# An attention and expert block: first V product in two pieces, unit work of VectorE spread over steps, tables loaded early, first rows in four transfers

## The diff under test

The rows of the first block come in four transfers of 128 rows each, and VectorE waits for each by itself. ScalarE runs a one-column Sqrt, Silu and Exp on a scratch column ahead of the first real one, so that the table load stands there, and its copies of a block's two column halves are placed around the next block's normalization; the store of the normalized rows comes after both. TensorE's products with W_v and the router go by column halves, around the transposes of the next block. The first scores of attention stand ahead of the last down projection. In the first step of a unit the V product is made in pieces of 128 and 384 columns with scores in between. VectorE's join, invert, split and turn of a unit stand behind the low maxima of steps 0, 1, 2 and 3, instead of all in step 0.

```diff
-            for k in range(2 * B):
+            for j in range(TB):
+                sp.dma_start(xs[:, j, :], xt[:, j, :]).then_inc(x_first[j], 16)
+            for k in range(1, 2 * B):
...
-            def copy_columns(k):
-                for c in range(C):
-                    act.wait_ge(tr_ready, C * k + c + 1)
-                    act.activation(xn_t[k][:, c, :], tr_ps[c], ACT.Copy).then_inc(xn_t_ready, 1)
+            def copy_columns(k, c):
+                act.wait_ge(tr_ready, C * k + c + 1)
+                act.activation(xn_t[k][:, c, :], tr_ps[c], ACT.Copy).then_inc(xn_t_ready, 1)
+
+            def store_normed(k):
                 act.wait_ge(xn_ready, 2 * (k + 1))
                 act.dma_start(xn_d[k * TB * P:(k + 1) * TB * P, :].rearrange("(t p) d -> p t d", p=P),
                               xn[:, k * TB:(k + 1) * TB, :]).then_inc(xn_stored, 16)
 
             act.wait_ge(pool_made, 7)
+
+            act.activation(std[1][:, 0:1], eps[:, 0:1], ACT.Sqrt)
             for k in range(2 * B):
                 act.wait_ge(stats_ready, k + 1)
                 act.activation(std[k % 2][:, :], mean_var[k % 2][:, :, 1], ACT.Sqrt, bias=eps[:, 0:1]).then_inc(std_ready, 1)
+                if k:
+                    copy_columns(k - 1, 0)
                 act.wait_ge(shift_ready, k + 1)
...
                 if k:
-                    copy_columns(k - 1)
-            copy_columns(2 * B - 1)
+                    copy_columns(k - 1, 1)
+                    store_normed(k - 1)
+            for c in range(C):
+                copy_columns(2 * B - 1, c)
+            store_normed(2 * B - 1)
             act.wait_ge(diff_ready, 1)
             act.activation(gate_t[:, 1, :], gate_t[:, 0, :], ACT.Exp).then_inc(gate_exp, 1)
+            act.activation(std[1][:, 0:1], eps[:, 0:1], ACT.Silu)
...
                 expert(t, t % 2, last=t == SLOTS - 1, beside=shared_with(t))
...
+                if t == SLOTS - 1:
+                    act.activation(std[1][:, 0:1], eps[:, 0:1], ACT.Exp)
...
                     for k in range(STEPS):
-                        if k == 0 and not begun:
-                            join_maxima(u + 1, 1 - h)
                         take_a(u + 2, h, k)
                         if k == STEPS - 2 and p == h and not begun:
                             turn_back(g - 1 + h, 1 - h)
                         take_high(u + 2, h, k)
+                        take_low(u + 2, h, k)
                         if k == 0 and not begun:
+                            join_maxima(u + 1, 1 - h)
+                        if k == 1 and not begun:
                             invert_sums(u - 1)
+                        if k == 2 and not begun:
                             split_maxima(u + 1, 1 - h)
-                        take_low(u + 2, h, k)
-                        if k == 0:
+                        if k == (0 if begun else 3):
                             turn_maxima(u + 1, 1 - h)
...
+            def values_logits(k, c):
+                pe.wait_ge(xn_t_ready, C * k + c + 1)
+                for j in range(TB):
+                    last = mm(vr_ps[k][:, j * P:(j + 1) * P], xn_t[k][:, c, j * P:(j + 1) * P], wvr[:, c, :],
+                              start=(c == 0 and j == 0), stop=(c == C - 1), skip_group_check=True)
+                if c == C - 1:
+                    last.then_inc(vr_ready, 1)
+
             for k in range(2 * B):
+                values_logits(k, 0)
                 if k < 2 * B - 1:
                     columns(k + 1)
-                pe.wait_ge(xn_t_ready, C * (k + 1))
...
+                values_logits(k, 1)
...
-            down(SLOTS - 1, (SLOTS - 1) % 4, last_y_ps)
...
-            def values_behind(q, kv, p, s, u, score):
+            def values_first(q, kv, p, s, u, score):
 
                 scores(q, kv, p, 1, s + 1, 1, None, (0,))
                 score_high(*score)
+                if u % 2 == 0:
+                    pe.wait_ge(v_staged, u // 2 + 1)
+                values(p, 0, s, u, slice(0, P))
                 score_low(*score)
                 scores(q, kv, p, 1, s + 1, 1, None, (1,))
-                if u % 2 == 0:
-                    pe.wait_ge(v_staged, u // 2 + 1)
-                values(p, 0, s, u)
+                values(p, 0, s, u, slice(P, HALF))
...
             scores(0, 0, 0, 0, None, 0)
+            down(SLOTS - 1, (SLOTS - 1) % 4, last_y_ps)
             pe.wait_ge(y_copied, SLOTS)
             scores(0, 0, 0, 0, None, 1)
```

More of the change, by code:

```diff
@@ L230, in build @@
         x_loaded = [sem(f"x_loaded{k}") for k in range(4)]
+        x_first = [sem(f"x_first{j}") for j in range(TB)]
         small_loaded = sem("small_loaded")
@@ L796, in _ @@
                     N_LN = 2
-                    dve.wait_ge(x_loaded[k], 16)
+                    if k:
+                        dve.wait_ge(x_loaded[k], 16)
                     if k >= 2:
@@ L800, in _ @@
                     for j in range(1 if k >= 2 else 0, TB):
+                        if k == 0:
+                            dve.wait_ge(x_first[j], 16)
                         last = nc.vector.bn_stats(stats[h][:, j, :], xs[:, t0 + j, :])
@@ L1428, in group @@
                             if kt == 0:
-                                values_behind(2 * p + h, h, p, s, u, (u + 2, ahead, 1 - p, kt))
+                                values_first(2 * p + h, h, p, s, u, (u + 2, ahead, 1 - p, kt))
                             else:
```

## The computation

```python
xn = _layernorm(x)                                  # x: (2, 1024, 256), no scale, no shift
x = x + attn(xn, W_q, W_k, W_v, W_o) + ffn(xn, Wr, Wg, Wu, Wd)

# attn: 16 heads of 16, 4 key/value heads, rotary positions, no mask
scores = jnp.einsum('bhqd,bhkd->bhqk', Qr, Kr) / HEAD_DIM ** 0.5
weights = jax.nn.softmax(scores, axis=-1)
out = jnp.einsum('bhqk,bhkd->bhqd', weights, V_rep)
return out.transpose(0, 2, 1, 3).reshape(b, s, d) @ W_o

# ffn: 8 experts, each token goes to its best 2
topk_logits, selected = jax.lax.top_k(router_logits, 2)
for e in range(8):
    w_e = jnp.where(selected == e, router_probs, 0.0).sum(axis=-1, keepdims=True)
    g = jnp.clip(jax.nn.silu(xn @ Wg[e]), -7.0, 7.0)
    out = out + ((g * (xn @ Wu[e])) @ Wd[e]) * w_e
```

## The kernel as it stood

| what | value |
|---|---|
| time, median of 3 runs | 502.69 us (502.63 to 502.95) |
| profiled execution, its time and its span | 502.98 us, span 501.0 us |
| busy share of the span: PE, ACT, DVE, POOL | 98%, 81%, 74%, 34% |
| chain that ended last: PE, ACT, DVE, DMA | 94%, 3%, 2%, 1% |
| granted TensorE clock | full in all slices |
| PE L1237 waits for the gain copy ACT L730, from 190 us on | 2.8 us in all, 13 times |
| PE L1237 of the unit boundary at 253 us starts | 253.98 us |
| ACT L730 waits for the score PE L1222, from 190 us on | 2.4 us in all, 13 times, 0.2 us at most |
| ACT L730 and L779 between 190 and 495 us | 598 ns and 1024 ns each |

### Its profile

How to read it: one execution, slowest core, us unless ns; L and a number is a source line. 1 busy time by engine, 2 the same in 40 slices (tenths; PEclk the granted TensorE clock), 3 DMA queues, 4 the chain that set the end, 5 groups by cost and what they waited for, 6 DMA issues and landing times.

```text
span 501.0 us, 10995 instructions
## 1 busy us (share of the span) xinstructions
PE 490.3 (98%) x3952; PEld 266.8 (53%) x3952; DVE 371.2 (74%) x870; ACT 407.4 (81%) x551; POOL 172.3 (34%) x214
## 2 busy tenths in 40 slices
PE   7999999999999999999999999999999999999997
PEld 7836999888888633433333334333333343334433
DVE  4683867977876578788888887888888888883113
ACT  2646766666665699999999999999999999997682
POOL 5007677544521002241551426523444225400000
PEclk9999999999999999999999999999999999999999
DMA  8992467755473122123133025013223212001101
GB/s 287 370 311 62 113 206 234 208 170 157 127 208 88 65 71 81 43 60 94 44 89 101 24 71 143 24 48 103 67 63 92 81 44 65 23 3 33 43 33 63
DMA packets 41428, 52.76 MB, mean 105 GB/s; under 512 B 9792, under 2 KB 27584, under 8 KB 41376
## 3 DMA queue, kind: packets, MB, share of 16 engines
q1 hardware_dynamic: 29152, 34.36, 22.9%
q0 software_dynamic: 3408, 9.31, 7.2%
q10 hardware_dynamic: 8816, 8.40, 5.0%
HBM read 36.18 MB, written 15.60 MB: 103 GB/s over the span
## 4 chain that ended last, share of the span: by engine, by line
PE 94%; ACT 3%; DVE 2%; DMA 1%; issue 0%; ACTq 0%
PE bank L1351 28%; PE bank L1341 16%; PE bank L1281 14%; PE bank L1220 9%; PE bank L1291 7%; PE bank L1237 5%; PE bank L1396 3%; PE bank L1181 3%; PE bank L1273 2%; PE bank L1259 2%; ACT xn_t L730 2%; PE bank L1337 2%; PE bank L1170 1%; DMA xs<-in_L_attn_x 1%; PE bank L1185 1%; PE bank L1155 1%
## 5 line engine op out<-in xcount | busy, mean ns | idle before, releaser
L779 ACT ACTIVATE big<-bank 128x1024 f32<-128x1024 f32 x256 | 247.9, 1024 | 10.1 <-PE bank L1341 10.1
L1351 PE MATMUL bank<-big,v_st 128*32 128x384 f32 (+2 forms) x1696 | 154.3, 436 | 0.0
L1341 PE MATMUL bank<-qs,kb 64*128 64x512 f32 x512 | 134.3, 420 | 0.7 <-ACT big L779 0.7
L991 DVE TENSOR_REDUCE mx<-bank 128x1 f32<-128x512 f32 x128 | 87.9, 687 | 29.0 <-PE bank L1230 24.6
L986 DVE TENSOR_REDUCE mx<-bank 128x1 f32<-128x512 f32 x128 | 87.8, 686 | 15.7 <-PE bank L1222 13.2
L730 ACT ACTIVATE xn_t<-bank 128x512 f32<-128x512 f32 x128 | 76.5, 598 | 21.9 <-PE bank L1259 14.4
L997 DVE CUSTOM_DVE_ANT_0 xn_t<-bank,xn_t 128x512 f32<-128x512 f32 x128 | 87.2, 681 | 0.0
L1341 PEld LDWEIGHTS bank<-qs,kb 64*128 64x128 f32 x512 | 63.9, 184 | 34.0 <-issue 16.7
L1281 PE MATMUL bank<-xn,work 128*128 128x128 f32 x624 | 76.0, 275 | 0.0
L1281 PEld LDWEIGHTS bank<-xn,work 128*128 128x128 f32 x624 | 72.9, 192 | 0.6 <-issue 0.5
L1351 PEld LDWEIGHTS bank<-big,v_st 128*32 128x32 f32 x1696 | 33.4, 108 | 69.2 <-issue 35.9
(11 more groups left out here) (149 smaller groups left out, 533.7 us busy)
## 6 DMA issues: line engine op xcount, KB each, us to landing
qs<-q_hl SPq DMA_DIRECT2D x64, 128.0 KB, 2.8
rows_out<-xn ACTq DMA_DIRECT2D x37, 128.0 KB, 3.0
ka<-k_hl SPq DMA_DIRECT2D x64, 64.0 KB
kb<-k_hl SPq DMA_DIRECT2D x64, 64.0 KB
xs<-in_L_attn_x SPq DMA_DIRECT2D x4, 512.0 KB, 6.3
big<-in_L_ffn_Wg SPq DMA_DIRECT2D x16, 128.0 KB, 6.6
big<-in_L_ffn_Wu SPq DMA_DIRECT2D x16, 128.0 KB, 6.7
big<-in_L_ffn_Wd SPq DMA_DIRECT2D x16, 128.0 KB, 6.5
```

Of the source, the lines that this page charges most:

```text
L779: act.activation(probs[kt % 2][:, 2 * j:2 * j + 2, :].rearrange("p r q -> p (r q)"), st_ps[j][:, :], ACT.Exp, scale=1.0 / math.sqrt(HD)).t ...
L991: nc.vector.reduce_max(mx[h][:, STEPS + k, 1:2], max_bank(v, i), axis=X_AXIS).then_inc(mx_taken, 1)
L1341: last = mm(out[i], kb[p][half[i], kt // QT, keys], qs[q][half[i], j, :], start=False, stop=True, skip_group_check=kt > 0)
L1351: last = mm(o_ps[32 * r:32 * (r + 1), columns], v_st[p][:, key_block(kt), :], probs[kt % 2][:, r, columns], start=(kt == 0 and columns.sta ...
```

## A guess before measuring

TensorE was taken to set the pace until attention, then ScalarE's exponentials, delayed by TensorE around units' first steps. 502.7 - 0.2 - 0.3 + 0.7 = 502.9 us, likeliest 502.6; range 500.8 to 504.0 us; faster 0.30, same 0.54, slower 0.16.

## Measured

About level: a run takes 0.26% more time than it did.

The changed kernel takes 504.23 us (median of 15 runs, 503.72 to 504.74) against 502.87 us (502.63 to 503.44) for the kernel before in the same comparison. The ratio is 1.0026, with a 95% interval from 1.0018 to 1.0034: slower by 0.9 to 1.7 us. The forecast was 502.6 us, with 504.0 us as its upper bound.

A forecast was written before the change was run, and what follows sets the result against it.

The forecast's parts named there:

- The piece would not fill the wait: Fourteen attention units: VectorE's transpose frees the first V piece's output bank at 253.83 us, gain copy releases TensorE at 253.98; nothing fills the wait.
- The split costs 0.15 us: V product of a unit's first step: two pieces take 0.36 + 0.78 us for 0.99 us, 0.15 us more.
- Less 0.1 us started sooner: Each unit's first step: an earlier start takes 0.1 us off the split's cost, leaving 0.05 us a unit, 0.7 us in all.
- The half credit: Units' first steps: since the split may also fill part of its wait, the likeliest time was put at 502.6 us, not 502.9.
- Scores ahead of the last down projection, 0.3 us gained: Handover to attention: first exponential goes before 171.43 us, where ScalarE idled 0.69 us; second still waits for last y copy; gain 0.3 us.
- The start, 0.2 us gained: Kernel start: first normalized rows come about 2 us sooner, but small transfers hold TensorE until 13.6 us, against 13.76; gain 0.2 us.
- VectorE's spread work binds nothing: Attention units: the maximum that frees the next score bank ends before TensorE gets there, so VectorE's spread work binds nothing.

## Review

### Why the prediction was wrong

The change is slower by 1.4 us, and the main cause is the V product of a unit's first step (step 0), cut in two with scores in between: TensorE needs 0.14 us more for it. The cut alone, put on the kernel before, cost 0.39% (0.25 to 0.52%), 1.9 us. With V whole again the changed kernel was at 0.9993 of the kernel before (0.9984 to 1.0002). The step grew from 2.61 to 2.75 us in each of 13 units, 1.8 us, and in the trace the median of no other step grew by more than 0.01 us.

**The piece would not fill the wait: right.** The prediction said that the first V piece finds its output bank taken until about the moment when the gain copy lets TensorE go on. It did: the piece started 0.64 us after the start of the gain copy, where TensorE had gone on at 0.65 us before, and at all 13 boundaries the profile shows it waiting for VectorE's transpose, 2.8 us in all. With VectorE's transpose cut from 0.71 to 0.45 us, so that the bank was free earlier (half of the output is left out), the piece did fill the gap: the step fell to 2.48 us and the kernel took 500.91 against 503.4 us. On the kernel before the same shorter transpose changed nothing (0.9995, 0.9986 to 1.0004).

**The split costs 0.15 us: right in size, told without its reason.** It measured 0.14 us (0.36 + 0.78 against 1.00 us). It is not the price of smaller products. The two pieces made one right after the other took 1.00 us, the step stayed at 2.61 us and the kernel at 502.99 against 503.4 us. It is the price of leaving V for scores and coming back. Nor is it the wait of the second exponential, whose scores stand behind the first piece: with the shorter transpose that wait was gone (1.94 us for the two exponentials, as before the change, where the changed kernel took 2.10 us), and the pieces still took 0.35 and 0.78 us. The Trainium skill, page "TensorEngine Tiling (Array Packing)", section Key Properties, says that changing the tiling mode, not only the tile, drains TensorE. V uses all 128 rows and 32 columns of the array, scores use 64 rows and 128 columns. By that rule each further visit to V costs a drain and adjacent pieces cost none; the runs agree, with 0.14 us and 0.00 us. That it is a drain and not another cost of changing over, no run shows.

**"Less 0.1 us started sooner", 0.05 us a unit and 0.7 us in all: this is the step that failed.** The prediction let the split pay back 0.1 us of its cost, because TensorE would start on the first piece sooner than on the low scores. I took the end of the transpose in the trace, 253.83 us, as the moment when TensorE can start. It starts 0.14 to 0.15 us later, at all 13 boundaries of the changed kernel (213.93 to 214.08 us at the one shown) and of the kernel before with the split alone. ScalarE's gain copy is answered in 0.05 us (213.92 to 213.97 us before). So the 0.1 us credit was 0.01 us, and the term was 0.14 us in 13 units and 0.05 us in the first, 1.9 us where 0.7 us stood. The half credit that moved the forecast from 502.9 to 502.6 us, for a partly filled wait, had no ground either, and it went against the prediction's own finding that nothing fills the wait.

**Scores ahead of the last down projection, 0.3 us gained: wrong in sign, small.** The first exponential starts at 170.25 instead of 171.43 us. But the second waits for the copy of the last down projection, which now stands behind the scores on TensorE. After the change (L1357 begins each pair of scores and L1361 ends it, L1313 is the down projection, L1066 its copy, L793 the exponential):

```profile
169.20 0.49 PE L1357 MATMUL bank<-ms,ones_r 64*128 64x512 f32 x2
...
169.87 1.13 PE L1313 MATMUL bank<-big,xn 128*128 x4
...
170.25 1.00 ACT L793 ACTIVATE big<-bank 128x1024 f32<-128x1024 f32 x1
171.03 0.42 DVE L1066 COPY xn<-bank 128x256 f32<-128x256 f32 x1 [1.30 <-PE bank L1313]
171.51 0.50 PE L1357 MATMUL bank<-ms,ones_r 64*128 64x512 f32 x2 [0.52 <-DVE xn L1066]
...
172.28 1.02 ACT L793 ACTIVATE big<-bank 128x1024 f32<-128x1024 f32 x1 [1.03 <-PE bank L1361]
```

ScalarE starts 1.2 us sooner and gives 1.03 us of it back in a wait. From the last expert product to the first gain copy it is 6.62 or 6.63 us in three traces with the old order and 6.73 to 6.75 us in five with the new one: 0.1 us lost. The cause of those last 0.1 us was not tried by itself.

**The start, 0.2 us gained: not resolved in size, and the path was wrong.** The prediction had the first normalized rows come about 2 us sooner, and TensorE held all the same until the last small transfer lands at 13.6 us. After the change ScalarE's part of the first rows was done at 9.44 instead of 10.01 us, 0.6 us sooner, and TensorE was still at its warm-up products then. The last small transfer landed at 11.5 us (issued at 3.3, 8.2 us to landing), and TensorE started with W_v at 13.47 us, right behind its second set of warm-up products (L1179):

```profile
L670 ACTq DMA_DIRECT2D sin_s<-rope_sin x1: 454/454/454, 3.3 to 3.3; - x1
...
DMA to landing us min/median/max: 8.2/8.2/8.2
```

```profile
11.24 2.40 PE L1179 MATMUL bank<-ident 128*128 128x128 f32 x20
...
13.47 1.06 PE L1185 MATMUL bank<-wvr,xn_t 128*128 128x128 f32 x8
```

In the four other traces with the new start these products began at 12.62 to 13.13 us, with the last small transfer landed by 11.9 us, and in three of them TensorE then stood idle for 0.36 to 0.78 us until ScalarE had normalized the second block. So what held TensorE was its warm-up products and, in those three, the second block's rows, and not the small transfers. Before the change, too, the profile names another releaser at 13.76 us: ScalarE's copy L672 of the first transposed block, which ended at about 13.6 us like the last small transfer. In the kernel before with the shorter transpose the two are apart: the transfer landed at 13.7 us, and TensorE went on at 14.24 us, behind the copy. The products with W_v and the router ended at 23.81 instead of 23.97 us, which is near the forecast gain by luck. The same moment lies between 23.97 and 24.46 us in three traces without the new start and between 23.68 and 24.15 us in five with it, so a single pair of traces can't size it. All parts but the V split together came to 0.9993 (0.9984 to 1.0002).

**VectorE's spread work binds nothing: right.** Step 0 took 2.75 us with the V split whether the work was spread or not, and 2.61 us with V whole either way. That holds with the full transpose; with the shorter one, spread and unspread work were not compared.

The sum with the terms read from the traces is 502.7 - 0.2 + 0.1 + 1.9 = 504.5 us, where 504.23 us was measured. It has the change at 1.8 us slower, where the times say 1.4 us (0.9 to 1.7 us). The last few tenths are open; the start is the term that the traces size least well.

### What to carry to other kernels

A piece of work moved into a wait pays only if all it needs is there before the wait begins; compare the release of its output bank with the end of that wait, and add what the releasing engine takes to be heard. Count how often TensorE changes between products of different tile shapes as a cost of its own, apart from how much it multiplies: here cutting a product was free and interrupting it was not. Before you put anything between two products, see whether they now run side by side on two halves of the array.

### What the runs showed of the hardware

Going from V (128 rows, 32 columns, fp32) to scores (64 rows, 128 columns) and back once more cost 0.14 us; the same V work cut in two but made in one go cost nothing. Two score products of 64 rows on different halves of the array took 0.43 us together and, with V between them, 0.43 us each; together with the interrupted V product that made the kernel 1.4% slower. VectorE's transpose of 128x512 out of PSUM took 0.71 us and of 128x256 0.45 us, and at 13 boundaries TensorE, waiting for the transpose of 128x512, started 0.14 to 0.15 us after its end in the trace; after ScalarE's copy it started in 0.05 us.
